# LSTM scan with high parts first and 32-column products, and gathers two experts further ahead of the scatters in the last layer

**Profile.** How to read it: one execution, slowest core, us unless ns; L and a number is a source line. 1 busy time by engine, 2 the same in 40 slices (tenths; PEclk the granted TensorE clock), 3 DMA queues, 4 the chain that set the end, 5 groups by cost and what they waited for, 6 DMA issues and landing times. The chain is left out here.

```text
span 5546.8 us, 203685 instructions
## 1 busy us (share of the span) xinstructions
PE 4668.2 (84%) x84710; PEld 3945.5 (71%) x84710; DVE 2446.6 (44%) x13761; ACT 1573.8 (28%) x9151; POOL 610.8 (11%) x597
## 2 busy tenths in 40 slices
PE   6775558999999999679999459965999999998655
PEld 5775137888888888568888336654999999997333
DVE  1113864455555555234444313325565565655211
ACT  2222222333333333222222001101444444444111
POOL 0000000121121201300100310013000000000244
PEclk6555565799999999869999779985555555555877
DMA  0000010243343434600000212212000000000333
GB/s 36 2 2 17 0 48 3 91 140 129 135 138 137 142 120 153 214 30 2 2 2 2 106 54 71 68 39 83 4 4 4 4 4 4 4 4 16 83 81 66
DMA packets 136913, 311.54 MB, mean 56 GB/s; under 512 B 17522, under 2 KB 104846, under 8 KB 120420
## 3 DMA queue, kind: packets, MB, share of 16 engines
q0 software_dynamic: 41856, 188.63, 10.7%
q1 hardware_dynamic: 89042, 104.96, 5.9%
q10 hardware_dynamic: 5138, 5.25, 0.3%
HBM read 238.61 MB, written 63.71 MB: 55 GB/s over the span
## 5 line engine op out<-in xcount | busy, mean ns | idle before, releaser
L319 PE MATMUL l_ifg<-l_lo,l_wp 128*128 128x8 f16 x12288 | 569.4, 169 | 3.1 <-DVE l_lo L414 3.0
L319 PE MATMUL l_ifg<-l_hi,l_wp 128*128 128x8 f16 x12288 | 559.9, 169 | 13.5 <-DVE l_hi L409 11.3
L319 PEld LDWEIGHTS l_ifg<-l_hi,l_wp 128*128 128x128 f16 x12288 | 451.1, 105 | 110.8 <-DVE l_hi L409 110.8
L319 PEld LDWEIGHTS l_ifg<-l_lo,l_wp 128*128 128x128 f16 x12288 | 462.4, 105 | 5.1 <-DVE l_lo L414 4.2
L363 ACT ACTIVATE l_s_if<-l_ifg 128x16 f32<-128x16 f32 x1024 | 187.4, 183 | 667.4 <-PE l_ifg L319 605.3
L1018 PE MATMUL l_ps_h<-l_rowsT,l_wbuf 128*128 128x128 f32 x1920 | 343.7, 298 | 24.2 <-issue 16.6
L398 DVE TENSOR_TENSOR l_fc<-l_s_if,l_cell 128x8 f32<-128x8 f32 x1024 | 171.4, 167 | 359.8 <-ACT l_s_if L363 358.3
L298 PE MATMUL l_ifg<-x_T,l_wx 128*128 128x128 f32 x768 | 293.9, 489 | 20.2 <-DVE l_wx L383 20.2
L1028 PE MATMUL l_ps_y<-l_wbuf,l_hid 128*128 128x256 f32 x960 | 298.1, 407 | 4.7 <-DVE l_y L1234 4.7
L1018 PEld LDWEIGHTS l_ps_h<-l_rowsT,l_wbuf 128*128 128x128 f32 x1920 | 271.1, 196 | 35.6 <-issue 20.9
L118 PE MATMUL l_pre<-l_hi,l_wp 128*128 128x8 f16 x4096 | 196.2, 171 | 105.8 <-ACT l_hi L211 105.8
(11 more groups left out here) (411 smaller groups left out, 11166.3 us busy)
## 6 DMA issues: line engine op xcount, KB each, us to landing
l2f_w<-in_L_ffn_W_dram SPq DMA_DIRECT2D x21, 1024.0 KB, 13.8
l_rows<-l_expert_in SPq DMA_DIRECT2D x120, 128.0 KB
l_expert_out<-l_y SPq DMA_DIRECT2D x120, 128.0 KB
l3f_w<-in_L_ffn_w_dram SPq DMA_DIRECT2D x48, 256.0 KB, 3.0
expert_in<-l2r_zeros SPq DMA_DIRECT2D x1, 5124.0 KB, 17.2
l2e_rows<-expert_in SPq DMA_DIRECT2D x7, 732.0 KB
expert_out<-l2e_y ACTq DMA_DIRECT2D x7, 732.0 KB
x_T<-in_xT_dram SPq DMA_DIRECT2D x1, 4096.0 KB, 12.9
```

Of the source, the lines that this page charges most:

```text
L319: last = nc.tensor.matmul(sums(p, g, m)[:, at:at + B], wp[:, part, k, cols(g, m)], state[j][:, k], start=False, stop=True, skip_group_chec ...
```

**Starting point.**

| | us |
|---|---|
| median of 3 runs | 5554.3 |
| lowest, highest | 5542.16, 5558.44 |
| profiled execution, its own time | 5548.52 |
| span of the profile | 5546.8 |
| TensorE busy in the span | 4668.2 (84%) |
| VectorE busy | 2446.6 (44%) |
| ScalarE busy | 1573.8 (28%) |
| GpSimd busy | 610.8 (11%) |

**Task.**

```python
def step(carry, xw_t):
    prev_h, prev_c = carry
    A = xw_t + prev_h @ Wh                     # (8, 1024)
    i, f, o = sigmoid(A[:, 0:H]), sigmoid(A[:, H:2*H]), sigmoid(A[:, 2*H:3*H])
    g = tanh(A[:, 3*H:4*H])
    next_c = f * prev_c + i * g
    next_h = o * tanh(next_c)
    return (next_h, next_c), next_h
```

**Modification.** In the LSTM the two parts of the state become tiles 32 columns wide, cleared once; VectorE still writes the first 8 columns, and TensorE multiplies all 32, adding zeros to the next 24 columns of PSUM. VectorE now forms high part and float32 state of both halves, and then both low parts. TensorE takes both halves' high parts for the first output half before any low part. In the experts a gather now goes out ahead of the scatter of five experts before.

```diff
+    WIDE = 4 * B
...
-        hi, lo = ([sb(f"{n}{j}", [P, KC, B], F16) for j in range(2)] for n in ("hi", "lo"))
+        hi_w, lo_w = ([sb(f"{n}{j}", [P, KC, WIDE], F16) for j in range(2)] for n in ("hi", "lo"))
+        hi, lo = ([t[:, :, 0:B] for t in wide] for wide in (hi_w, lo_w))
...
                             for g in gates:
+                                bank = (pre_o if g == O_ else pre_ifg)[p][m].rearrange("p g n -> p (g n)")
+                                first = (0 if g == O_ else g) * COLS + at
                                 for part in reversed(range(PARTS)):
-                                    last = nc.tensor.matmul(sums(p, g, m)[:, at:at + B], wp[:, part, k, cols(g, m)],
+                                    last = nc.tensor.matmul(bank[:, first:first + WIDE], wp[:, part, k, cols(g, m)],
                                                             state[j][:, k], start=False, stop=True,
                                                             skip_group_check=True)
...
                         pe.wait_ge(hi_ready[0], q + 1)
-                        recur(0, 0, hi, (I_, F_, G_))
-                        recur(1, 0, hi, (I_, F_, G_))
+                        recur(0, 0, hi_w, (I_, F_, G_))
+                        recur(1, 0, hi_w, (I_, F_, G_))
+                        pe.wait_ge(hi_ready[1], q + 1)
+                        recur(0, 1, hi_w, (I_, F_, G_))
                         pe.wait_ge(lo_ready[0], q + 1)
-                        recur(0, 0, lo, (I_, F_, G_))
-                        pe.wait_ge(hi_ready[1], q + 1)
-                        recur(0, 1, hi, (I_, F_, G_))
-                        recur(1, 0, lo, (I_, F_))
+                        recur(0, 0, lo_w, (I_, F_, G_))
                         pe.wait_ge(lo_ready[1], q + 1)
-                        recur(0, 1, lo, (I_, F_, G_)).then_inc(ifg_pre[0], 1)
-                        recur(1, 0, lo, (G_,))
-                        recur(1, 1, hi, (I_, F_, G_))
-                        recur(1, 1, lo, (I_, F_, G_)).then_inc(ifg_pre[1], 1)
+                        recur(0, 1, lo_w, (I_, F_, G_)).then_inc(ifg_pre[0], 1)
+                        recur(1, 1, hi_w, (I_, F_, G_))
+                        recur(1, 0, lo_w, (I_, F_, G_))
+                        recur(1, 1, lo_w, (I_, F_, G_)).then_inc(ifg_pre[1], 1)
                         for m in range(KC):
                             for k in range(KC):
-                                for state in (hi, lo):
+                                for state in (hi_w, lo_w):
                                     last = recur(m, k, state, (O_,))
                             last.then_inc(o_pre[m], 1)
...
+            for t in (*hi_w, *lo_w):
+                ch.link(nc.vector.memset(t[:], 0.0))
...
                             nc.vector.tensor_tensor(this, s_o[m][:], tc[m][:], ALU.mult).then_inc(h_ready[m], 1)
+                        for m in range(KC):
+                            this = ring[:, p, m, s * B:(s + 1) * B]
                             dve.wait_ge(hi_ready[m], q + 2)
                             dve.wait_ge(h_ready[m], q + 1)
                             nc.vector.tensor_tensor(lo[j][:, m], this, hi[j][:, m], ALU.subtract
...
                 for e in range(3):
                     gather(e)
-                for e in range(E):
-                    scatter(e)
+                for e in range(E + 2):
                     if e + 3 < E:
                         gather(e + 3)
+                    if e >= 2:
+                        scatter(e - 2)
```

**Outcome.** New time over old: 0.9733, so faster.

| | us |
|---|---|
| kernel before, median of 4 runs beside it | 5556.37 |
| kernel after, median of 4 runs | 5404.66 (5403.0 to 5409.51) |
| after / before | 0.9733, 95% interval [0.9714, 0.9752] |
| span of the profile, before and after | 5546.8 and 5403.6 |

What follows compares the result with a forecast made beforehand. The prediction took a ring through GpSimd to bound the experts, and a ring of low part, matmuls, activations and products the LSTM. Its terms summed as 5554 - 113 + 3 = 5444 us, range 5400 to 5485.

Steps and rivals of the forecast that it cites:

- a ring: Last layer's routed experts: result, four scatters on GpSimd, next gathers behind them, rows landing, TensorE; 22.09 us an expert.
- 13 experts x 8.7 us = 113 us: Last layer's routed experts: experts 3 to 15 each save about 8.7 us once the wait for gathered rows goes.
- the one expert read for it: Last layer's experts before the change: scatters 22.09 us apart from expert to expert, with TensorE idle for 9.07 us.
- TensorE's own time, 13.0 us: Last layer's experts: TensorE's work per expert without its idle time, 22.09 - 9.07 = 13.0 us.
- GpSimd's 13.4 us an expert: Last layer's experts after the change: GpSimd's scatters and gathers, 13.0 us plus a little overhead, taken as 13.4 us.
- 4 x 1.4: Last layer's experts: GpSimd's time for one expert's four gathers, put at 5.5 us beside 7.5 us of scatters.
- the row of twelve small products quoted: LSTM before the change: profile row read as small products following one another every 0.027 us at half clock.
- The LSTM's term, +3 us: LSTM over 512 steps: +15 us at half clock or -5 us at full clock, taken as +3 us.
- (a): LSTM: product spacing 0.027 us at half clock, 0.026 us at full clock, so a faster clock should win little.
- (b): LSTM's new order: 24 products instead of 20 add 0.11 us a step; the low part comes about 0.09 us sooner.
- (c): LSTM net per step: +0.03 us at half clock, -0.01 us at full clock; +15 or -5 us over 512 steps.
- The way to a slower kernel: LSTM: 32-column products at half clock take 0.053 us, a step about 3.9 us, kernel about 6180 us; chance of slower 0.04.

**Why the prediction was right in direction and range, and short by a sixth in its main term.**

The kernel went from 5556.4 to 5404.7 us. The forecast was 5444 us, within 5400 to 5485: the right way and inside the range, but near its lower edge. The range reached 44 us below the forecast and no term of the sum stood for that, so that it held is in part luck.

**The main cause: gathers no longer queue behind the scatters of a fresh result.** The prediction said that an expert's time was set by a ring: result, four scatters on GpSimd, four gathers behind them, rows landing, TensorE. That is shown. With the new order of gathers and scatters alone the kernel took 5416.2 us against 5548.2, and the experts' block, from the first gather to the end, fell from 363.1 to 227.4 us; in the whole change it is 228.0 us. TensorE's waits for gathered rows fell from 126.3 us in 14 waits to 9.4 us in one. With two of the four scatters left out in the old order, TensorE's wait fell from 9.07 to 5.29 us and an expert from 22.8 to 18.9 us on average; the two issues of 1.85 us that the ring lost are 3.7 us.

**The step that failed is the size of that term: "13 experts x 8.7 us = 113 us" against 135.1 us measured.** The first thirteen intervals between the scatters of one expert and those of the next show where the difference lies. The kernel before, first scatters of experts 0 and 13:

```profile
5214.17 1.64 POOL L2240 DMA_INDIRECT out_dram<-l3e_res,l3f_place  x1 [14.87 <-DVE l3e_res L2321]
...
5510.63 1.61 POOL L2240 DMA_INDIRECT out_dram<-l3e_res,l3f_place  x1 [10.81 <-DVE l3e_res L2321]
```

The kernel after, first scatters of experts 0, 10 and 13:

```profile
5207.76 1.64 POOL L2246 DMA_INDIRECT out_dram<-l3e_res,l3f_place  x1 [0.30 <-issue]
...
5336.31 1.61 POOL L2246 DMA_INDIRECT out_dram<-l3e_res,l3f_place  x1 [0.30 <-DVE l3e_res L2328]
...
5367.43 1.54 POOL L2246 DMA_INDIRECT out_dram<-l3e_res,l3f_place  x1 [3.13 <-issue]
```

They fell from 296.5 to 159.7 us, by 136.8 us: 24 us more than 113. The block as a whole gained 135.1 us, as the first scatter came 1.7 us later behind the first gather. The 24 us have three parts.
- **The ring was longer than the one expert read for it: 9 us.** It took 22.09 us there, but 296.5 / 13 = 22.8 us on average. TensorE's wait was 9.0 us each time, so its own work took 13.8 us, against 11.57 us with no gap in it. In the kernel before, the granted clock fell during the gap, and the work just behind it ran slowly (columns: stretch, its length, busy us and counts of TensorE, its weight loads, VectorE, ScalarE and GpSimd, then the granted clock, the busy share of the DMA engines and GB/s):

```profile
5311.00:5315.00 4.00, 0.15 (x1) 0.00 (x0) 0.00 (x0) 1.26 (x2) 3.08 (x4) 1.00 0.58 66
5315.00:5320.00 5.00, 0.00 (x0) 0.00 (x0) 0.00 (x0) 0.00 (x0) 2.74 (x3) 0.65 0.34 105
5320.00:5322.00 2.00, 1.78 (x9) 1.78 (x10) 0.00 (x0) 0.00 (x0) 0.00 (x0) 0.50 0.00 0
5322.00:5324.00 2.00, 2.00 (x8) 1.65 (x8) 1.51 (x3) 0.00 (x0) 0.00 (x0) 0.67 0.00 0
```

  After 9 us of idleness the eight transposes took 1.97 us at 1.2 GHz; with no gap they take 1.04 us at 2.4 GHz. The products of the last layer behind them took 4.4 to 5.7 us, against 4.0 us. The Trainium skill, "TensorE: Matmul & The Clock Gate", section "HAM oscillation — how this bites in real kernels", describes a loop in which waits for DMA drop the clock each time round; this trace agrees, with 0.50 behind the gap. The prediction took TensorE's own time, 13.0 us, from such an iteration. So taking the wait away also took away what the slow clock added to the ring.
- **GpSimd's 13.4 us an expert was too high: 5 us.** It measured 128.55 / 10 = 12.86 us. The prediction put TensorE and GpSimd level, at 13.0 us each; it is GpSimd that sets the pace of the block: through these ten intervals it issues with 0.3 to 0.45 us between one instruction and the next, and its last scatters end the kernel. TensorE is not held back for most of the block, since the gathers run ahead and the scatters may lag, up to the two result buffers. What the lag costs is small: with half of the scatters left out of the changed kernel the block fell from 228.0 to 213.5 us, by 14.5 us, of which 3.7 us are the last expert's own two issues.
- **Three of the thirteen intervals have no gathers in them: 9 us.** The gathers of experts 3 to 5 moved ahead of the first scatter, into 14.87 us in which GpSimd had stood idle; these twelve issues are 12 x 1.35 = 16 us. So the gathers are used up after ten intervals, and the next three took 5367.43 - 5336.31 = 31.1 us, 10.4 each, where the prediction's 13.4 makes 40.2. They are longer than four scatters, 4 x 1.85 = 7.4 us, because the kernel lets an expert's scatters start only when those of the expert before have landed: 3.1 us of waiting, which the profile of the kernel before, at its last expert, puts down to that landing (3.08 us).

Two slips in the working did not matter: 4 x 1.4 is 5.6 us and not 5.5 (four gathers measure 5.4), and the row of twelve small products quoted gives 0.029 us from one to the next, where shorter groups give 0.027.

**The distance was not what mattered.** With each expert's gathers moved only just ahead of one expert's scatters, instead of five experts ahead, the kernel took 5416.8 us, the same as with the full new order (5416.2 us); the block was 232.6 us.

**The LSTM's term, +3 us, had the right mechanism and missed by about 11 us.** The LSTM gained 9.6 us between the two profiles (1277.7 to 1268.1 us), some 7 us against the mean of four profiles that leave it alone, 1275.5 us. The prediction's parts: (a) small products follow one another hardly faster at full clock, so doubling the clock wins little: right. The changed kernel shows both levels, since the clock fell to 0.50 for the last 30 us of its LSTM, where no projections stand between the steps any more and TensorE is less busy:

```profile
5050.00:5060.00 10.00, 9.19 (x271) 8.13 (x272) 5.92 (x50) 4.19 (x32) 0.00 (x0) 1.00 0.02 4
5068.00:5070.00 2.00, 1.49 (x53) 1.33 (x49) 1.47 (x12) 0.95 (x8) 0.00 (x0) 1.00 0.00 0
5080.00:5090.00 10.00, 8.09 (x262) 7.55 (x258) 5.85 (x48) 4.26 (x32) 0.00 (x0) 0.50 0.01 3
```

Eight pairs of products of 32 columns, first at 1.00, then at 0.50:

```profile
5068.17 0.20 PE L322 MATMUL l_o<-l_hi,l_wp 128*128 128x32 f16 x2
...
5068.52 0.20 PE L322 MATMUL l_o<-l_lo,l_wp 128*128 128x32 f16 x2
...
5073.11 0.21 PE L322 MATMUL l_o<-l_hi,l_wp 128*128 128x32 f16 x2
...
5073.49 0.21 PE L322 MATMUL l_o<-l_lo,l_wp 128*128 128x32 f16 x2
```

Fourteen products lie between the first and the last pair: 0.35 / 14 = 0.025 us each at full clock, 0.38 / 14 = 0.027 us at half. The Trainium skill, the same page, section "Wait — 56ns, not 53.3ns?", gives a least distance of about 25 ns between small matmuls; the trace agrees, with these 0.025 us at full clock. (b) The new order costs a little at half clock: right. With the order alone, on 8 columns, the LSTM took 1285.0 us and the kernel 5558.3 us, ratio 1.0019 [1.001, 1.0029]. (c) At full clock the change was forecast to win 5 us, at half clock with the wider products to lose 15: the LSTM won 7 to 10. The term of +3 us was a mix of both clocks, where the full clock came about for all but the last 30 us. Per step the forecast was -0.01 us at full clock and +0.03 at half. Activations of the gates one step apart, behind the last projections, show it, in the kernel before (clock 0.50):

```profile
5091.58 0.18 ACT L363 ACTIVATE l_s_if<-l_ifg 128x16 f32<-128x16 f32 x1
...
5094.04 0.18 ACT L363 ACTIVATE l_s_if<-l_ifg 128x16 f32<-128x16 f32 x1
```

and in the kernel after, at 1.00 and at 0.50:

```profile
5068.36 0.18 ACT L365 ACTIVATE l_s_if<-l_ifg 128x16 f32<-128x16 f32 x1 [0.20 <-PE l_ifg L322]
...
5070.81 0.18 ACT L365 ACTIVATE l_s_if<-l_ifg 128x16 f32<-128x16 f32 x1 [0.20 <-PE l_ifg L322]
...
5083.36 0.18 ACT L365 ACTIVATE l_s_if<-l_ifg 128x16 f32<-128x16 f32 x1 [0.23 <-PE l_ifg L322]
...
5085.86 0.18 ACT L365 ACTIVATE l_s_if<-l_ifg 128x16 f32<-128x16 f32 x1 [0.23 <-PE l_ifg L322]
```

A step took 2.46 us before, 2.45 us after at full clock, and 2.50 us after at half clock. So what gained is the clock that came with the wider products, and hardly the order, which by itself costs 9.5 us at half clock and gains some 3 us at full clock, which lies within the 3.5 us by which profiles of one and the same LSTM differ: in the new order, going from 8 to 32 columns took the LSTM from 1285.0 to 1268.1 us; in the old one it fell from 1275.5 to 1271.1 us.

**The way to a slower kernel did not come about.** It needed 32-column products that at half clock no longer hide their weight loads and follow one another every 0.053 us, which would make a step 3.9 us long. Full clock was granted within the first 20 us of the LSTM and held to its last 30 us; and in those last 30 us, at half clock, the products followed one another every 0.027 us and a step took 2.50 us. So half clock throughout would have cost some 512 x 0.04 = 20 us, an estimate from these steps, and not the 740 us of that way.

What was not isolated: how much of the 135 us is due to the clock behind the gaps and how much to the gaps as such, since one comes with the other. The rows give 13.8 - 11.57 = 2.2 us an expert for the former, some 29 us over thirteen, which is an estimate.

**What to carry to other kernels.**

When one queue issues both what feeds a pipeline and what drains it, put the feeding transfer ahead of the drain that waits for a fresh result; one place was enough here, and only then look at the queue's total time. When an idle gap is to go, take the engine's own time from an iteration without a gap: the work behind the gap may have run at the lower clock. Take a loop's time as the mean of many iterations: one expert read 22.09 us here, thirteen 22.8. And count the first and last iterations by themselves, since work moved into the idle time ahead of the loop leaves the loop for good.

**What the runs showed of the hardware.**

Twenty-four columns of zeros on each small product changed the granted clock of a stage of 1270 us from 0.50 to between 0.98 and 1.00, while TensorE was no busier by the profile (199 us of 200 before, 185 after). Only in the stage's last 30 us, where TensorE was busy 8.1 of 10 us instead of 9.2, did the clock fall back to 0.50; in the old order with 32 columns it wavered between 0.66 and 1.00 there, by stretches of 5 to 10 us. That twice the clock was worth so little is the other side of it: width and clock together gave 0.3% of the stage in the old order (1275.5 to 1271.1 us) and 1.3% in the new one (1285.0 to 1268.1 us).

For GpSimd an indirect gather of 128 rows took 1.3 to 1.4 us from one issue to the next and an accumulating scatter 1.85 to 1.9 us. Four of each are the 12.86 us an expert that set the pace of the changed block.
